# Three projections, the bias sum and normalisation steps moved in the middle batches, with four low halves between the maxima

## The diff under test

In the middle batches the job table is new: `q 2` goes from step 13 to step 10, the second half of `k 2` from step 10 to step 11, and the third piece of the next batch's first v from step 29 to step 30 (and two jobs of step 28 change places). GpSimd's bias sum moves from step 14 to 12, its normalisation of the next batch's rows from 17 to 19, and the second split of the context from 24 to 25. Three steps of each layernorm on VectorE move by one or two gaps. `V_FIRST` and `A_FIRST` set how many of the drains VectorE and ScalarE do ahead of the rest in a few steps. `LOWS_BETWEEN` puts the low halves of step u-2 between the two maxima in steps 10, 12, 16 and 22. `WHOLE` is empty, so `low_whole` is never used. LAST keeps the old table under the name LAST_TABLE.

```diff
 JOBS = {
...
-    10: [("k", 2, 1)],
+    10: [("q", 2, 0)],
+    11: [("k", 2, 1)],
     12: [("h", 0, 0), ("v", 1, 2)],
-    13: [("q", 2, 0)],
...
-    28: [("k", 0, 1), ("v", 0, 1)],
-    29: [("v", 0, 2)],
-    30: [("v", 0, 3)],
+    28: [("v", 0, 1), ("k", 0, 1)],
+    30: [("v", 0, 2), ("v", 0, 3)],
...
+LOWS_BETWEEN = {10: 1, 12: 2, 16: 2, 22: 1}
+ROWS_NORM = {(6, 4): 0, (7, 4): 1, (8, 0): 2, (8, 3): 3, (9, 4): 4, (10, 0): 5, (10, 2): 6, (10, 4): 7}
+NEXT_NORM = {(12, 4): 0, (13, 0): 1, (13, 4): 2, (14, 0): 3, (15, 0): 4, (15, 4): 5, (16, 0): 6, (16, 4): 7}
+OUTER_STEPS = {"power1": 8, "rows": 11, "power0": 14, "sum": 14, "next": 17, "ctx0": 22, "ctx1": 24}
+INNER_STEPS = {"power1": 8, "rows": 11, "power0": 14, "sum": 12, "next": 19, "ctx0": 22, "ctx1": 25}
+V_FIRST = {3: 3, 19: 3, 24: 1}
+WHOLE = ()
+A_FIRST = {5: 0, 6: 0, 13: 3, 22: 0, 29: 3}
+INNER_ROWS_NORM = {(7, 0): 0, (7, 4): 1, (8, 0): 2, (9, 1): 3, (9, 4): 4, (10, 0): 5, (10, 2): 6, (10, 4): 7}
+INNER_NEXT_NORM = {(12, 4): 0, (13, 0): 1, (13, 4): 2, (14, 2): 3, (15, 0): 4, (15, 4): 5, (16, 2): 6, (16, 4): 7}
...
+        self.inner = prev and nxt
+        self.pool_step = INNER_STEPS if self.inner else OUTER_STEPS
...
-                    if body.own and u == 14:
+                    if body.own and u == body.pool_step["sum"]:
...
-                            normalise(0, b + 1, x_in, x_in)   # in step 17
+                        if u == body.pool_step["next"]:
...
+                    if body.inner:
+                        first = A_FIRST.get(u, first)         # ScalarE; V_FIRST on VectorE
...
-                        done = {FIRST: FIRST_EARLY, LAST: LAST_EARLY}.get(body, {}).get(u, 0)
+                        done = {FIRST: FIRST_EARLY, LAST: LAST_EARLY}.get(body, LOWS_BETWEEN).get(u, 0)
...
                         highest(b, u)
-                        for j in range(done):
+                        for j in range(0 if whole else done):
                             low_turned(b, u - 2, j)
...
                         highest(b, u + 1)
```

More of the change, by code:

```diff
@@ L82 @@
 JOBS = {
+    0: [("w", 1, 0), ("k", 1, 0)],
+    2: [("w", 1, 1)],
+    3: [("k", 1, 1)],
+    4: [("w", 1, 2), ("q", 1, 0)],
+    6: [("w", 1, 3)],
+    7: [("v", 1, 0)],
+    8: [("v", 1, 1), ("k", 2, 0)],
+    10: [("q", 2, 0)],
+    11: [("k", 2, 1)],
+    12: [("h", 0, 0), ("v", 1, 2)],
+    14: [("v", 1, 3)],
+    15: [("q", 3, 0)],
+    16: [("h", 1, 0), ("w", 0, 0)],
+    18: [("w", 0, 1)],
+    19: [("l", 0, 0)],
+    20: [("k", 3, 0), ("w", 0, 2)],
+    21: [("k", 3, 1)],
+    22: [("w", 0, 3)],
+    23: [("x", 0, 0), ("x", 1, 0)],
+    24: [("v", 0, 0), ("k", 0, 0)],
+    27: [("q", 0, 0), ("r", 0, 0)],
+    28: [("v", 0, 1), ("k", 0, 1)],
+    30: [("v", 0, 2), ("v", 0, 3)],
+}
+LAST_TABLE = {
     0: [("w", 1, 0), ("k", 1, 0)],
@@ L147 @@
             12: [("h", 0, 0)], 14: [("h", 1, 0)], 16: [("l", 0, 0)], 22: [("r", 0, 0)]}
-LAST_JOBS = {u: [job for job in JOBS.get(u, []) if job not in LAST_STEPS_OF] +
+LAST_JOBS = {u: [job for job in LAST_TABLE.get(u, []) if job not in LAST_STEPS_OF] +
              [job for job, at_step in LAST_STEPS_OF.items() if at_step == u] for u in range(UNITS)}
@@ L933, in step @@
                     if body.prev:
-                        if u == 8:
+                        if u == body.pool_step["power1"]:
                             power(1, b - 1)
-                        if u == 11 and body.own:
+                        if u == body.pool_step["rows"] and body.own:
                             pool.wait_ge(first_pads, 16)
@@ L959, in step @@
                     if body.nxt:
-                        if u == 14:
+                        if u == body.pool_step["power0"]:
                             power(0, b + 1)
-                        if u == 17:
+                        if u == body.pool_step["next"]:
                             normalise(0, b + 1, x_in, x_in)
-                        if u == 22:
+                        if u == body.pool_step["ctx0"]:
                             if body.own:
@@ L969, in step @@
                             split_ctx(b + 1, 0)
-                        if u == 24:
+                        if u == body.pool_step["ctx1"]:
                             split_ctx(b + 1, 1)
@@ L1941, in low_turned, with low_whole @@
                    pt_h[:, n % 2, keys, toks]).then_inc(pt_lo, 1)
+            def low_whole(b, n):
+                toks = slice((n // 2 % 2) * P, (n // 2 % 2 + 1) * P)
+                v.wait_ge(pt_hi, at(b, 2 * UNITS, 2 * n + 2))
+                lo(pt_l[:, n % 2, :, toks], turned[:, :, :], pt_h[:, n % 2, :, toks]).then_inc(pt_lo, 2)
             def low_first(p):
@@ L1952, in between @@
                 if body.prev:
-                    n = {(6, 4): 0, (7, 4): 1, (8, 0): 2, (8, 3): 3, (9, 4): 4, (10, 0): 5, (10, 2): 6, (10, 4): 7}.get((u, gap))
+                    n = (INNER_ROWS_NORM if body.inner else ROWS_NORM).get((u, gap))
                     if n is not None:
@@ L1971, in between @@
                 if body.nxt:
-                    n = {(12, 4): 0, (13, 0): 1, (13, 4): 2, (14, 0): 3, (15, 0): 4, (15, 4): 5,
-                         (16, 0): 6, (16, 4): 7}.get((u, gap))
+                    n = (INNER_NEXT_NORM if body.inner else NEXT_NORM).get((u, gap))
                     if n is not None:
@@ L2003, in step @@
                     jobs = body.results(u)
-                    done = 0
+                    done, whole = 0, False
                     if body.own and u >= 2:
-                        done = {FIRST: FIRST_EARLY, LAST: LAST_EARLY}.get(body, {}).get(u, 0)
+                        whole = body.inner and u in WHOLE
+                        done = {FIRST: FIRST_EARLY, LAST: LAST_EARLY}.get(body, LOWS_BETWEEN).get(u, 0)
                     late = [(what, c) for what, c in jobs if body is LAST and done and what[0] == "r"]
@@ L2009, in step @@
                     first = len(jobs) if u % 2 == 0 else 1
+                    if body.inner:
+                        first = V_FIRST.get(u, first)
                     for what, c in jobs[:first]:
@@ L2014, in step @@
                         highest(b, u)
-                        for j in range(done):
+                        if whole and done:
+                            low_whole(b, u - 2)
+                            done = 2
+                        for j in range(0 if whole else done):
                             low_turned(b, u - 2, j)
@@ L2040, in step @@
                     if (body.prev if u < 2 else body.own) and done < 1:
-                        low_turned(b, u - 2, 0)
+                        if whole:
+                            low_whole(b, u - 2)
+                            done = 2
+                        else:
+                            low_turned(b, u - 2, 0)
                     between(body, u, 3)
```

## The computation

```python
x = x + tanh(g_xattn) * xattn(layernorm(x), ctx, Wq, Wk, Wv, Wo, bo)   # softmax(q k^T / 8) v, then @ Wo + bo
x = x + tanh(g_ffn) * ffn(layernorm(x), router, w1, wg, w2)            # top 2 of 8 experts, capacity 1.25
```

## Where the time went without the edit

| what | value |
|---|---|
| median of three runs | 1709.8 us |
| profiled execution's own time | 1709.52 us |
| its span | 1707.8 us |
| TensorE busy (PE) | 1640.7 us, 96% of the span |
| VectorE busy (DVE) | 1262.5 us, 74% |
| ScalarE busy (ACT) | 1048.9 us, 61% |
| GpSimd busy (POOL) | 672.5 us, 39% |
| mean granted TensorE clock | 0.996 of full speed |

### Profiler output for the unedited kernel

How to read it: one execution, slowest core, us unless ns; L and a number is a source line. 1 busy time by engine, 2 the same in 40 slices (tenths; PEclk the granted TensorE clock), 3 DMA queues, 4 the chain that set the end, 5 groups by cost and what they waited for, 6 DMA issues and landing times.

```text
span 1707.8 us, 33525 instructions
## 1 busy us (share of the span) xinstructions
PE 1640.7 (96%) x12454; PEld 1494.2 (87%) x12454; DVE 1262.5 (74%) x2597; ACT 1048.9 (61%) x2179; POOL 672.5 (39%) x629
## 2 busy tenths in 40 slices
PE   6999999999999999999999998989999999999997
PEld 5788888888888888888888886889999999999997
DVE  6888888888888888888888878666565656547443
ACT  5767766666766767667766667536454555546443
POOL 3352444444345345345245334423343422332322
PEclk9999999999999999999999999999999999999999
DMA  4300210111121121031031032314423421341211
GB/s 127 125 26 1 93 71 26 76 75 39 56 96 38 36 106 48 15 124 51 13 125 39 14 137 72 134 42 110 115 39 108 113 37 29 109 115 29 38 33 27
DMA packets 60555, 115.49 MB, mean 68 GB/s; under 512 B 6616, under 2 KB 48480, under 8 KB 59776
## 3 DMA queue, kind: packets, MB, share of 16 engines
q1 hardware_dynamic: 37104, 79.24, 13.1%
q0 software_dynamic: 15392, 18.66, 6.1%
q10 hardware_dynamic: 7920, 15.73, 2.6%
HBM read 90.27 MB, written 57.42 MB: 86 GB/s over the span
## 4 chain that ended last, share of the span: by engine, by line
PE 73%; DVE 13%; issue 5%; POOL 4%; ACT 3%; DMA 2%; POOLq 0%; ACTq 0%; DVEq 0%; SPq 0%; another core or an unknown queue 0%
PE ring L1236 11%; PE turned L1130 10%; PE ffn L1093 10%; PE ffn L1095 10%; PE ffn L1094 10%; PE scores L1118 9%; DVE neg_max L1931 5%; PE ring L1093 3%; PE ring L1095 3%; PE ring L1094 3%; DVE pt_l L1708 3%; PE ring L1202 1%; DMA out<-y,y_token 1%; PE ring L1204 1%; POOL lists L884 1%
## 5 line engine op out<-in xcount | busy, mean ns | idle before, releaser
L918 POOL TENSOR_SCALAR probs<-probs,row_rec 128x1024 f32<-128x1024 f32 x254 | 282.3, 1124 | 465.9 <-DVE row_rec L2035 454.4
L1472 ACT ACTIVATE pt_h<-turned 128x512 fp32r<-128x512 f32 x512 | 278.7, 601 | 208.1 <-PE turned L1130 208.1
L1708 DVE TENSOR_TENSOR pt_l<-turned,pt_h 128x512 fp32r<-128x512 f32 x512 | 331.6, 680 | 6.4 <-ACT pt_h L1472 6.4
L1931 DVE TENSOR_REDUCE neg_max<-scores 128x1 f32<-128x1024 f32 x256 | 302.3, 1217 | 34.7 <-PE scores L1118 34.6
L1130 PE MATMUL turned<-ident,probs 128*128 128x128 f32 x2048 | 281.1, 279 | 27.0 <-DVE pt_l L1708 19.6
L1130 PEld LDWEIGHTS turned<-ident,probs 128*128 128x128 f32 x2048 | 223.9, 141 | 94.9 <-issue 61.6
L1528 ACT ACTIVATE probs<-scores,neg_max 128x1024 f32<-128x1024 f32 x256 | 285.3, 1116 | 13.8 <-DVE neg_max L1931 12.6
L1236 PE MATMUL ring<-pt_h,v_hl 128*128 128x256 f32 x1024 | 261.3, 293 | 0.8
L1236 PE MATMUL ring<-pt_l,v_hl 128*128 128x256 f32 x1024 | 250.7, 283 | 0.0
L2301 DVE TENSOR_TENSOR act_f<-ffn,silu 128x256 f32<-128x256 f32 (+1 forms) x232 | 108.4, 467 | 125.7 <-ACT silu L1642 114.8
L1236 PEld LDWEIGHTS ring<-pt_h,v_hl 128*128 128x128 f32 x1024 | 195.7, 191 | 4.9 <-issue 3.6
(11 more groups left out here) (260 smaller groups left out, 3903.0 us busy)
## 6 DMA issues: line engine op xcount, KB each, us to landing
lists<-pads SPq DMA_DIRECT2D x8, 4160.0 KB
w_raw<-w_t ACTq DMA_DIRECT2D x10, 1024.0 KB, 8.7
e_rows<-lists SPq DMA_DIRECT2D x26, 390.0 KB
ctx_raw<-ctx_t SPq DMA_DIRECT2D x15, 512.0 KB, 3.8
wg_raw<-wg_t ACTq DMA_DIRECT2D x5, 1024.0 KB, 7.7
x_in<-x SPq DMA_DIRECT2D x8, 512.0 KB, 4.1
x_sum<-x SPq DMA_DIRECT2D x8, 512.0 KB, 3.9
out<-x_sum SPq DMA_DIRECT2D x8, 512.0 KB, 2.9
```

Source lines behind the costliest of these rows:

```text
L918: nc.gpsimd.tensor_scalar(probs[:, k, :], probs[:, k, :], row_rec[:, k:k + 1], 1.0, ALU.mult, ALU.mult).then_inc(scaled, 1)
L1472: return nc.scalar.activation(dst, src, ACT.Copy)
L1708: return nc.vector.tensor_tensor(dst, src, hi_part.bitcast(F32), ALU.subtract)
L1931: nc.vector.tensor_reduce(neg_max[:, k:k + 1], scores[:, n % 2, :].rearrange("p (a c) -> p a c", a=2), AX.XY, ALU.max, negate=True).then_i ...
```

## A guess before measuring

TensorE was taken to bound the middle batches, with only its idle time to win. Low parts 5 us plus GpSimd 2 us less 1.5 us gave 5.5 us less; the forecast was 1704.0 us, between 1697 and 1711.

## On the chip

Run time went down by 0.61%.

The kernel after takes 1698.82 us (median of 6 runs, 1695.39 to 1700.08), the kernel before 1708.69 us (6 runs, 1707.39 to 1710.7). The ratio is 0.9939, with a 95% interval of 0.9927 to 0.9951: 9.9 us or 0.6% faster.

A forecast was written before the change was run, and what follows sets the result against it.

The forecast's parts named there:

- only the time in which TensorE stands still can be won: Middle batches: TensorE is busy nearly all of the time; its transposes' waits scale to 13.6 us over six batches.
- The wait of 0.72 us at step 16: Step 16: low halves behind the first maximum end about 1.2 us earlier, and the transposes' 0.72 us wait goes.
- The similar gain forecast for step 22: Step 22: low halves between the maxima were expected to gain about as much as at step 16.
- 5 us for the low halves by themselves: Six middle batches: half of the 10.3 us that transposes wait for low parts was counted as won, 5 us.
- its other side at 1716 us: Four steps: second exponent 0.64 us later per low half, TensorE waits about 1 us per batch net; slower had chance 0.16.
- The 2 us for GpSimd's scaling: Middle batches, notably step 12: more lead for normalisation and scaling wins 2 us of the 3.3 us wait for GpSimd.
- steps of its own slack: GpSimd in the middle batches: the 2.40 us sum moves to where GpSimd has time, helping the 2 us gain.
- The 1.5 us set against the gain: Middle batches: later second maximum delays exponent, reciprocal and scaling, and step 13 loses a wait-covering projection; 1.5 us lost.

## Looking back

### Why the prediction was right in its sign and range, and wrong in part of its reasons

The forecast was 1704.0 us, 5.8 us under the 1709.8 then known, in a range of 1697 to 1711; its terms add up to 5.5 us. Measured were 1698.82 us, 9.9 us less than 1708.69.

The main cause: TensorE bounds the middle batches, and it is stopped less in them. A middle batch takes 129.70 instead of 131.49 us with the same matmuls, and six of them 10.7 us less. The parts of the change do not add up to this one by one. The low halves between the maxima (the low parts of the attention weights, written between VectorE's two maxima of a step) and the moved projections are worth 5.6 us each in the finished kernel (1704.4 us without either one, 1698.8 with both), and both together are worth nothing while a small VectorE instruction, the layernorm step that adds epsilon to the variance, can fall beside GpSimd's bias sum: put into the kernel before without the other moves, they gave 1711.49 us, and with the sum back in step 14 and that layernorm step back ahead of the maxima, the finished kernel took 1708.41 us. The instruction, a `tensor_scalar` on 128x4 elements, then takes 2.27 instead of 0.16 us, the maxima come late, and the pair of steps at 14 takes 9.88 instead of 8.23 us: 1.65 x 6 = 9.9 us.

Point by point:

- That only the time in which TensorE stands still can be won holds as far as its work goes, which stayed the same. As the trace counts it, idle time fell by 0.87 us per middle batch and busy time by 0.91, and busy time includes the modelled ends of matmuls. The waits that the trace names for TensorE's matmuls, from which the forecast took its terms, fell from 11.0 to 6.8 us in 600 us, about 5.5 us over six batches, and cover half of the gain.
- The wait of 0.72 us at step 16 went, as forecast: the pair of steps there lost 0.60 us in every kernel with the low halves between the maxima. The similar gain forecast for step 22 did not come: that pair grew by 0.12 us. At step 10 nothing changed (8.19 us with and without), and at step 12 the low halves are worth 0.54 us in the finished kernel.
- The first step that failed counted 5 us for the low halves by themselves. Alone in the kernel before they gave none (1709.20 us, ratio 1.0004, 0.9995 to 1.0014): 0.61 us per batch was won at step 16, 0.63 lost at steps 12 and 13. At steps 12 and 13 GpSimd's scaled tiles still came late (0.54 us) and a projection waited 0.51 us for a buffer drained behind the later exponent. This is the later second maximum that the prediction put into its other side at 1716 us; its effect was there, and it took back what was won and no more. The low halves also cost 0.17 us at step 18 in the three kernels that had them without the moved normalisations and the new order of the drains, the copies of TensorE's results out of its buffers.
- The 2 us for GpSimd's scaling were too small. The reason was right (moving the projections ahead of step 12 gives the normalisation and the scaling more lead): all of the 2.5 us in 600 us of trace went, and with the old table of jobs 0.55 us came back at step 12 of a batch. The move also took the projection out of the place where it would wait, so that steps 12 and 13 together, with the same work, lost 0.81 us per batch.
- The bias sum was said to move into steps of its own slack, and the small layernorm step had no term at all. That misses what decides: the two must not meet. With the low halves and the new table of jobs in the kernel before, moving the small step alone behind the maxima took 1711.49 us to 1701.36, with the sum left where it was; the sum's move takes it out of the way from the other side, which was not tried alone. The row for this stood in the trace of the kernel before, where the same instruction took 0.86 us and ended with the sum, and it was not read. The Trainium skill, "SBUF — State Buffer", section "Who interferes with whom", says that a `tensor_scalar` can run in a mode that uses the ports shared with GpSimd, and that whoever issues first holds them for its whole instruction; the trace agrees, with 1.87 us for the four elements, ending 0.04 us behind the sum. That it is the port, and not something else the two share, no run here shows.
- The 1.5 us set against the gain, for the later maximum and the emptier step 13, did not come: step 13 paid nothing, and the only pair that grew otherwise than by moved work, at step 22, grew by 0.12 us per batch, 0.7 us over six.
- Not forecast and small: the pair of steps 6 and 7 lost 0.25 us per batch, in all kernels that had the moved layernorm steps and drains and in none without, and these two were not told apart. The pair of steps 0 and 1 took about 7.85 us from the third middle batch on in the kernels with the new table, and 8.02 with the old one and any of the other changes; why it took up to 8.48 in the kernel before stays open.
- So the sign owes something to luck. The terms were added as if each stood by itself, and the move that decides had none: for the same low halves and projections without it the forecast would have been much the same, and they took 1711.49 us.

### What to carry to other kernels

TensorE was busy 96% of the time here, and the changes to its helpers did not add: each was worth what the next wait left of it, from nothing to 5.6 us for the same low halves. Measure a change of several parts by taking single parts out of the finished kernel as well as by putting them in alone. And look in the trace for tiny instructions with long records: here a 4-element operation took 0.86 us where it takes 0.16 undisturbed, without a cost, and two changes elsewhere made that 1.87 us and put it on the path.

### What the runs showed of the hardware

A held instruction shows no wait in the records; its duration grows instead. The same `tensor_scalar` of 128x4 elements took 0.16 us with GpSimd idle and 0.86, 1.87 and 2.27 us beside GpSimd's sum, each time to the sum's end within 0.05 us. Not every VectorE instruction is held: where the `tensor_scalar` took 1.87 us, a `tensor_tensor` started 0.14 us behind the start of the sum and took 0.42 us, as it does elsewhere. The maxima (`tensor_reduce`) that overlapped the sum took 2.35 us for two, as elsewhere. The Trainium skill says in the same section of "SBUF — State Buffer" that a `tensor_reduce` never contends on trn2; the trace agrees.

TensorE's clock is not the same in all executions of the same instructions. In batch 0, whose program the change leaves alone, the granted clock of the kernel after had a mean of 0.79 from 60 to 68 us, so part of it was spent at the 1.2 GHz level; before it was 1.00 there. TensorE began 48 matmuls in that stretch, and 67 before, where the same work stands 1.0 us earlier. In both executions it had just stood still for 1.90 us; the eight transposes behind that took 1.82 us in the one and 1.16 in the other. After:

```profile
60.56 1.82 PE L1167 MATMUL turned<-ident,probs 128*128 128x128 f32 x8 [1.90 <-DVE pt_l L1747]
```

and before:

```profile
59.54 1.16 PE L1130 MATMUL turned<-ident,probs 128*128 128x128 f32 x8 [1.90 <-DVE pt_l L1708]
```

The columns of the next rows are the stretch, its length, busy time and count of PE, PEld, DVE, ACT and POOL, granted clock, DMA share and GB/s; after:

```profile
60.00:68.00 8.00, 7.44 (x48) 6.85 (x48) 5.31 (x9) 4.97 (x10) 2.22 (x2) 0.79 0.49 213
```

and before:

```profile
60.00:68.00 8.00, 8.00 (x67) 7.29 (x66) 6.62 (x10) 5.56 (x12) 2.22 (x2) 1.00 0.49 213
```

Batch 0 took 130.57 us after and 129.08 before. The 10.3 us that the span lost are 10.7 in the middle batches and 2.1 behind them, less 1.5 in batch 0 and 1.0 ahead of its first scores. The program behind the middle batches is the same in all eight kernels, and that part took from 765.1 to 769.8 us in their profiled executions; why it differs stays open.
